# One of four token groups' mean and variance moved from VectorE to ScalarE in a fused layer norm, attention and feed kernel

**Trace summary.** The page is one execution under the profiler, slowest core; times in us unless marked ns, Lnnn a source line. Parts: engine busy times, 40 slices in busy tenths (PEclk is TensorE's granted clock), DMA queues, the critical chain, the costliest instruction groups (busy, mean ns, idle before and its releaser), DMA issues.

```text
span 424.8 us, 7806 instructions
## 1 busy us (share of the span) xinstructions
PE 394.7 (93%) x2285; PEld 232.4 (55%) x2285; DVE 384.2 (90%) x790; ACT 330.8 (78%) x532; POOL 382.0 (90%) x216
## 2 busy tenths in 40 slices
PE   3568789799999999999999999999999999999996
PEld 3334435355556665556555665665655566666664
DVE  2979899999999999999999999999999998888675
ACT  4649656988788888888788888888788888888650
POOL 1679597999999999999999999999999999999952
PEclk9757989999999999999999999999999999999999
DMA  7907249687787888777767788877775556668642
GB/s 221 288 23 149 51 99 218 140 169 189 178 169 181 198 197 192 152 162 184 176 167 178 176 194 198 187 156 173 176 173 128 129 131 135 150 148 150 148 100 99
DMA packets 167475, 68.27 MB, mean 161 GB/s; under 512 B 133280, under 2 KB 167456, under 8 KB 167456
## 3 DMA queue, kind: packets, MB, share of 16 engines
q1 hardware_dynamic: 167456, 68.04, 69.4%
HBM read 18.22 MB, written 16.78 MB: 82 GB/s over the span
## 4 chain that ended last, share of the span: by engine, by line
PE 73%; DVE 4%; POOL 2%; issue 1%; DVEq 0%; ACT 0%; POOLq 0%; ACTq 0%
PE product L456 13%; PE product L454 13%; PE product L455 13%; PE result_bank L493 6%; PE result_bank L472 6%; PE result_bank L474 6%; PE result_bank L473 6%; PE turned L456 3%; PE turned L454 3%; PE turned L455 3%; PE result_bank L466 3%; DVE sums L1146 1%; DVE pooled L1160 1%; POOL attn L916 1%; DVE xs L1175 1%
## 5 line engine op out<-in xcount | busy, mean ns | idle before, releaser
L454 PE MATMUL product<-z_turned,w_hi 128*128 128x512 f16 x320 | 123.5, 386 | 9.6 <-DVE w_lo L1033 4.7
L455 PE MATMUL product<-z_turned,w_hi 128*128 128x512 f16 x320 | 123.3, 385 | 0.0
L456 PE MATMUL product<-z_turned,w_lo 128*128 128x512 f16 x320 | 123.3, 385 | 0.0
L1146 DVE TENSOR_TENSOR_SCAN sums<-w,zero_bank 128x512 f32<-128x512 f32 x64 | 77.3, 1210 | 0.6 <-issue 0.6
L1160 DVE TENSOR_TENSOR_SCAN pooled<-keys,zero_bank 128x512 f32<-128x512 f32 x64 | 76.9, 1202 | 0.1
L908 POOL TENSOR_TENSOR keys<-keys,w 128x1024 f32<-128x1024 f32 x32 | 75.7, 2367 | 0.0
L641 ACT ACTIVATE w<-product,att_bias,att_scale 128x512 f32<-128x512 f32 x64 | 49.7, 776 | 27.8 <-PE product L456 25.7
L701 ACT ACTIVATE z<-xs,z_bias,rs 128x256 f32 (+1 forms) x124 | 69.4, 588 | 2.0 <-DVE z_bias L1133 2.0
L473 PE MATMUL result_bank<-w_hi,d_turned 128*128 128x256 f16 x256 | 69.8, 273 | 0.0
L474 PE MATMUL result_bank<-w_lo,d_turned 128*128 128x256 f16 x256 | 69.8, 273 | 0.0
L472 PE MATMUL result_bank<-w_hi,d_turned 128*128 128x256 f16 x256 | 69.8, 273 | 0.0
(11 more groups left out here) (115 smaller groups left out, 653.7 us busy)
## 6 DMA issues: line engine op xcount, KB each, us to landing
xs<-in_L_attn_hidden_states SPq DMA_DIRECT2D x32, 512.0 KB, 4.7
result<-xs SPq DMA_DIRECT2D x31, 512.0 KB, 5.0
d_turned<-d_parts SPq DMA_TRANSPOSE x32, 4.7
result<-xs SPq DMA_DIRECT2D x2, 256.0 KB, 2.2
z_turned<-z_parts SPq DMA_TRANSPOSE x31, 4.5
wka_nat<-in_L_attn_Wka SPq DMA_DIRECT2D x1, 256.0 KB, 3.0
w_nat<-in_L_attn_Wk SPq DMA_DIRECT2D x1, 256.0 KB, 5.6
w_nat<-in_L_ffn_weight SPq DMA_DIRECT2D x1, 256.0 KB, 7.0
```

Source lines behind the costliest of these rows:

```text
L454: pe.matmul(bank[:], w_hi[m][:, f, rows], turned[:, 0, :, f], start=(f == 0), stop=False)
L455: pe.matmul(bank[:], w_hi[m][:, f, rows], turned[:, 1, :, f], start=False, stop=False)
L456: last = pe.matmul(bank[:], w_lo[m][:, f, rows], turned[:, 0, :, f], start=False, stop=(f == H - 1))
L1146: dve.tensor_tensor_scan(sums[:, k % 2, h], w[:, k % 2, h], zeros, 0.0, ALU.add, ALU.add).then_inc(sum_done, 1)
```

**Timings so far.**

| what | value |
|---|---|
| time, median of three | 425.88 us (425.69 to 426.94) |
| profiled execution, own time and span | 426.67 us, 424.8 us |
| granted TensorE clock, mean of the span | 0.972 |
| busy over the span: TensorE, VectorE, ScalarE, GpSimd | 394.7, 384.2, 330.8, 382.0 us |
| busy from 100 to 400 us (300 us): TensorE, VectorE, ScalarE, GpSimd | 299.4, 285.2, 254.4, 294.5 us |
| granted TensorE clock from 100 to 400 us | 1.00 |
| bn_stats (L1077), bn_aggr (L1086) on VectorE, mean of one | 413 and 163 ns |

**Task.**

```python
def _layernorm(x, axis=-1, eps=1e-05):
    m = jnp.mean(x, axis=axis, keepdims=True)
    v = jnp.var(x, axis=axis, keepdims=True)
    return (x - m) / jnp.sqrt(v + eps)
...
    x = L0_attn_hidden_states
    xn = _layernorm(x, axis=-1)
    x = x + attn_ref(xn, ...) + ffn_ref(xn, ...)
...
# attn_ref: a second layer norm of xn, then
        keys = jnp.einsum('bsd,ed->bse', h, Wk) + bk
        values = jnp.einsum('bsd,ed->bse', h, Wv) + bv
        key_att = jnp.einsum('bsd,ed->bse', keys, Wka) + bka
        keys_weight = jnp.exp(key_att / jnp.sqrt(jnp.asarray(d_model, h.dtype)))
        keys_weight = keys_weight / jnp.cumsum(keys_weight, axis=1)
        pooled_keys = jnp.cumsum(keys_weight * keys, axis=1)
        return pooled_keys * values
# ffn_ref: xn quantised to a 6 bit grid in blocks of 32 features, times a quantised weight, plus a bias
```

**Patch.** From tile 8 on, VectorE reads only groups 0 to 2 of a tile. Group 3 is read by ScalarE twice: an Identity with an accumulated sum, a Copy that scales the sum to the mean, and a Square of (mean - x) with an accumulated sum. In the step that makes a group's coefficients VectorE waits for the last square, copies the four tiles' means into mean_var and scales the four sums of squares into it, and then goes on to the radicand. Counts of semaphores follow.

```diff
@@ -150,6 +150,9 @@
         x_sq = sb("x_sq", [P, GROUP, J])
         early = sb("early_mean_var", [P, GROUP, J, 2])
         unused = sb("unused", [P, 2, J, D], F16)
+        last_sum = sb("last_sum", [P, GROUP])
+        last_mean = sb("last_mean", [P, GROUP])
+        last_sq = sb("last_sq", [P, GROUP])
         rad_ln = sb("rad_ln", [P, 2, GROUP, J])
         rad = sb("rad", [P, 2, GROUP, J])
         rs_guess = sb("rs_guess", [P, 2, GROUP, J])
@@ -209,6 +212,8 @@
         aggr_done = sem("aggr_done")
         early_stat = sem("early_stat")
         early_taken = sem("early_taken")
+        last_stat = sem("last_stat")
+        last_taken = sem("last_taken")
         rad_step = sem("rad_step")
         half_done = sem("half_done")
         lnr_done = sem("lnr_done")
@@ -685,6 +690,39 @@
 
                     act.wait_ge(early_stat, made)
                     act.activation(early[:, t, :, 1], x_sq[:, t], ACT.Copy, scale=1.0 / D).then_inc(early_stat, 1)
+
+                def last_ready():
+
+                    if runs(n, AHEAD):
+                        wait(act, x_in[(k + AHEAD) % UNROLL], 16 * ((n + AHEAD) // UNROLL) + 16)
+                        if k % GROUP == 2 and k > 2:
+                            wait(act, last_taken, 2 * ((n - 2) // GROUP))
+
+                def last_sums():
+
+                    if runs(n, AHEAD):
+                        r = (k + AHEAD) % GROUP
+                        act.activation(unused[:, 0, r], xs[:, (n + AHEAD) % X_RING, J - 1], ACT.Identity,
+                                       accum_out=last_sum[:, r:r + 1]).then_inc(last_stat, 1)
+
+                def last_means():
+
+                    if runs(n, AHEAD):
+                        r = (k + AHEAD) % GROUP
+                        wait(act, last_stat, 3 * (n - 2) + 1)
+                        act.activation(last_mean[:, r:r + 1], last_sum[:, r:r + 1], ACT.Copy, scale=1.0 / D).then_inc(last_stat, 1)
+
+                def last_mean_made():
+
+                    if runs(n, AHEAD):
+                        wait(act, last_stat, 3 * (n - 2) + 2)
+
+                def last_squares():
+
+                    if runs(n, AHEAD):
+                        r = (k + AHEAD) % GROUP
+                        act.activation(unused[:, 1, r], xs[:, (n + AHEAD) % X_RING, J - 1], ACT.Square, scale=-1.0,
+                                       bias=last_mean[:, r:r + 1], accum_out=last_sq[:, r:r + 1]).then_inc(last_stat, 1)
 
                 def share(h):
                     if runs(n, 0):
@@ -790,8 +828,13 @@
                     guess(1)
                     take_keys(1)
                     log_sum(1)
+                    last_ready()
                     share(1)
+                    last_sums()
+                    last_means()
+                    last_mean_made()
                     take_value()
+                    last_squares()
                     normalise(0)
                     normalise(1)
                     normalise(2)
@@ -1073,7 +1121,7 @@
                         return
                     q, r = (t, t) if t is not None else (n + AHEAD, (k + AHEAD) % GROUP)
                     wait(dve, x_in[r % UNROLL], 16 * (q // UNROLL) + 16)
-                    for j in range(J):
+                    for j in range(J if t is not None else J - 1):
                         dve.bn_stats(bn[:, r % GROUP, j, :], xs[:, q % X_RING, j]).then_inc(bn_done, 1)
 
                 def tile_mean_var(t=None):
@@ -1081,14 +1129,21 @@
                         return
                     q, r = (t, t) if t is not None else (n + AHEAD, (k + AHEAD) % GROUP)
                     if t is not None or k == 2:
-                        wait(dve, bn_done, J * (q + 1 if q < 2 else q))
-                    for j in range(J):
+                        wait(dve, bn_done, J * (q + 1 if q < 2 else q) if q < 8 else 31)
+                    for j in range(J if t is not None else J - 1):
                         dve.bn_aggr(mean_var[:, r % GROUP, j, :], bn[:, r % GROUP, j, :]).then_inc(aggr_done, 1)
 
                 def take_early(t):
 
                     dve.wait_ge(early_stat, 4 * (t - 1))
                     dve.tensor_copy(mean_var[:, t], early[:, t]).then_inc(early_taken, 1)
+
+                def take_last():
+
+                    wait(dve, last_stat, 3 * (n - 1))
+                    dve.tensor_copy(mean_var[:, :, J - 1, 0], last_mean[:]).then_inc(last_taken, 1)
+                    dve.tensor_scalar(mean_var[:, :, J - 1, 1], last_sq[:], 1.0 / D, None, ALU.mult).then_inc(last_taken, 1)
+                    wait(dve, last_taken, 2 * ((n - 1) // GROUP))
 
                 def radicand(which):
                     if grouped(k) and runs(n, 3):
@@ -1099,7 +1154,9 @@
                                 wait(dve, aggr_done, J * (k + 3))
                                 wait(dve, early_taken, min(k + 2, 1))
                             else:
-                                wait(dve, aggr_done, J * (n + AHEAD))
+                                wait(dve, aggr_done, J * (n + AHEAD) if k == 1 else 3 * (n + 8) + 1)
+                                if k > 1:
+                                    take_last()
                             wait(dve, lnr_done, c)
                             dve.tensor_scalar(rad[:, 0, lo:hi], mean_var[:, lo:hi, :, 1], LN_EPS, None, ALU.add).then_inc(rad_step, 1)
                         else:
@@ -1140,7 +1197,7 @@
                 def sum_weights(h):
                     if runs(n, 0):
                         if h == 0 and k > 2 and runs(n, AHEAD):
-                            wait(dve, bn_done, J * (n + AHEAD))
+                            wait(dve, bn_done, 3 * (n + 8) + 1)
                         wait(dve, w_done, 2 * n + 1 + h)
                         wait(dve, share_done, 2 * (n - 2) + 1 + h)
                         dve.tensor_tensor_scan(sums[:, k % 2, h], w[:, k % 2, h], zeros, 0.0, ALU.add, ALU.add).then_inc(sum_done, 1)
```

**After the run.** The kernel now needs 0.53% more time.

| | before | after |
|---|---|---|
| time, median of six runs each, side by side | 425.77 us (425.06 to 426.94) | 428.60 us (427.31 to 429.15) |
| profiled execution, own time and span | 426.67 us, 424.8 us | 429.15 us, 427.4 us |
| VectorE busy from 100 to 400 us | 285.2 us | 279.0 us |
| ScalarE busy from 100 to 400 us | 254.4 us | 270.2 us |

The ratio after to before is 1.0053, 95% interval 1.0035 to 1.0071: slower by 2.8 us.

The account below looks back on a forecast made before the run. TensorE and GpSimd, almost without a gap from 100 to 400 us, were taken as the bound. Six groups at 0.4 us (2.4 us) plus 0.3 us in step 2 made 2.7 us slower: 428.5 us, range 425.5 to 431.3.

Parts of the forecast that it names:

- Time off VectorE is worth little by itself: From 100 to 400 us, time taken off VectorE gains at most GpSimd's 2.0 us of waits for ScalarE's value copy.
- 0.4 us on each of six groups: Delay from the coefficient step and the value copy in the step after: 0.4 us per four-tile group, 2.4 us in all.
- The chain inside the step: Coefficient step: sum and mean push the log, then square, copies, radicand (1.0 us later), pooled scan and attn (248.75 to 249.2).
- 0.3 us in step 2: Step 2: ScalarE's sum and mean go ahead of the value copy, costing 0.3 us.
- the forecast sum of 2.7 us: Whole kernel: 2.4 us over six groups plus 0.3 us in step 2, 2.7 us slower in all.
- ScalarE 96% busy: ScalarE's added reads and mean, 1.1 us a tile, were to make it 96% busy instead of 85%.
- The cost of the reads themselves: ScalarE's sum and squared read: starts 0.4 and 0.5 us apart, with a mean of about 0.2 us.
- The other way round: Earlier value copy, radicand's delay within slack, GpSimd's 2.0 us of waits gone: 424.6 us; faster was given 0.08.

**Why the prediction was right, and where its sizes were off.**

**The main cause.** 428.5 us was forecast. The kernel lost 2.8 us (428.60 against 425.77 us) because in the step that makes the coefficients of four tiles (the coefficient step, one in four) VectorE now waits for a square that ScalarE makes in the same step. VectorE runs in the order of its list, so the pooled scan (a running sum) behind the radicand comes 0.85 us later. GpSimd needs that scan for attn, the product of values and pooled keys that TensorE then transposes, and waits for it 0.89 us in the first group and 0.34 to 0.43 us in each of the five others. GpSimd and TensorE run almost without a gap and don't get that back: where nothing holds attn up it comes about 11.65 us after the one before, and the transposes are 11.69 to 11.73 us apart, so a delay of GpSimd shrinks by less than 0.1 us in a step. With all reads on ScalarE kept and only that wait taken away, the kernel took 426.75 us, 0.7 us above the 426.04 us of the kernel before beside it. With the square moved one instruction (0.5 us) later in ScalarE's list and the same work everywhere it took 431.57 us, and VectorE's waits for it doubled, from 2.9 to 5.8 us.

**Not the load on ScalarE.** ScalarE reading three tiles of four, all but the one of the coefficient step, took 425.21 us against 426.04 us before; reading that one alone took 430.53 us. One read in four, in the step that waits for it, cost 4.5 us (part of it in the step after, where VectorE with its full reads doesn't catch up); three in four, in the other steps, cost nothing.

**Time off VectorE is worth little by itself.** This was said from GpSimd's waits, 2.0 us from 100 to 400 us, as the bound of any gain, and no run goes against it. Where ScalarE read only the three other tiles, these waits fell to 1.6 us and the kernel came out 0.2% faster (ratio 0.9979, 0.9965 to 0.9994). In the kernel with the whole change the shorter VectorE work shows only as a loss that is smaller than it would be: in the kernel that reads on ScalarE in the coefficient step alone, the step after it took 12.41 us from transposes to transposes, in the kernel after 12.14.

**0.4 us on each of six groups.** From the first group to the end the transposes of the kernel after fell behind by 2.63 - 0.15 = 2.48 us, 0.41 a group; 2.4 us was forecast. About 0.27 of each comes in the coefficient step and most of the rest in the step after, where GpSimd waits for the value copy as it did before, but no longer has slack ahead of TensorE. The value copy is ScalarE's copy of the value product, which attn needs too. TensorE's transposes at the end of the coefficient step and of the step after it, in the kernel after:

```profile
251.88 1.06 PE L498 MATMUL result_bank<-ident,attn 128*128 128x128 f32 x8
...
264.02 1.06 PE L498 MATMUL result_bank<-ident,attn 128*128 128x128 f32 x8 [0.25 <-POOL attn L964]
```

The slack was smaller than forecast. Before, 0.27 us lay between the end of attn and the transposes, and the forecast took all of it as free. Where the transposes do wait for attn they start 0.14 us after its end (attn 262.60 + 1.28, transposes 264.02; and 250.47 + 1.27, 251.88), so only 0.13 us was free: in the coefficient step attn came 0.40 us later and the transposes 0.27.

**The chain inside the step** was right in its links. Its sizes differed. The step measured began 1.32 us later in the kernel after, which is taken off here; the log is ScalarE's second of the step, right ahead of the square:

| | forecast, us | measured, us |
|---|---|---|
| second log starts (244.50 before) | 245.1 | 244.78 |
| square read | 245.8 | 245.89 |
| radicand starts (245.43 before) | 246.4 | 246.28 |
| pooled scan starts (247.01 before) | 248.0 | 247.86 |
| attn starts (248.75 before) | 249.2 | 249.15 |

The log was pushed by half of the 0.6 us forecast: 0.38 of the 0.66 us that the sum and the mean add to the list fell into idle time ahead of it. From the log's start to the end of the square's accumulator read 1.11 us passed, where the forecast left 0.7: the square starts 0.52 us after the log and takes 0.50, and the read ends 0.09 us after it. From there to the radicand 0.39 us passed, where 0.6 was forecast for the copies. That these three errors nearly cancelled is luck.

**0.3 us in step 2.** GpSimd's attn of step 2 came 16.64 us after the one before it in the kernel before (it waited for the pooled scan) and 17.01 us in the kernel after, where it waits for the value copy, behind sum and mean. Before, then after:

```profile
51.91 1.27 POOL L916 TENSOR_TENSOR attn<-val,pooled 128x512 f32<-128x512 f32 x1 [5.07 <-ACT val L657]
...
68.55 1.28 POOL L916 TENSOR_TENSOR attn<-val,pooled 128x512 f32<-128x512 f32 x1 [2.87 <-DVE pooled L1160]
```

```profile
51.11 1.28 POOL L964 TENSOR_TENSOR attn<-val,pooled 128x512 f32<-128x512 f32 x1 [5.08 <-ACT val L662]
...
68.12 1.28 POOL L964 TENSOR_TENSOR attn<-val,pooled 128x512 f32<-128x512 f32 x1 [3.23 <-ACT val L662]
```

That is 0.37 us. The kernels in which ScalarE reads in step 2 all show 16.99 to 17.01 us, the one in which it doesn't 16.65. That the transposes at the start of step 4 were only 0.15 us later than before is chance: this profile had reached the transposes of step 2 0.79 us earlier than that of before (52.53 against 53.32), ahead of any instruction that changed, and in step 3 it lost 0.46 us (16.02 against 15.56 between transposes) with a lower granted clock (0.71 from 80 to 85 us, against 1.00). So that the forecast sum of 2.7 us comes within 0.1 us of the measured 2.8 is in part luck.

**ScalarE 96% busy** was wrong: it was 90% (270.2 of 300 us). The sum was off in itself: 1.1 us in each step of about 11.7 us is 9%, which on top of 85% makes 94%. The cost of the reads themselves was right:

```profile
L705 ACT ACTIVATE unused<-xs x24: 402/406/411, 66.5 to 338.1; 128x256 f16 x20, 128x256 f16<-128x256 f32 x4
...
L724 ACT ACTIVATE unused<-xs,last_mean x24: 494/497/499, 67.9 to 341.7; 128x256 f16 x20, 128x256 f16<-128x256 f32 x4
```

Starts behind them are 0.40 and 0.49 us apart, and the mean takes 0.19 to 0.26. Less came out than 94%, in part because the last tiles of the window have no statistics left to take (the reads end at 341.7 us), and the records of neighbouring instructions overlap, so durations can't simply be added. The Trainium skill (ScalarE: Activation LUTs, What ACT_TABLE_LOAD costs) gives an instruction with immediate scale and bias 186 ns + 0.833 ns per element and 93 ns more for a bias that is a column: by it an estimate of 399 and 492 ns for 256 elements. The trace agrees: 406 and 497 ns.

**The other way round**, that the delay stays within the slack and the waits for the value copy go, to 424.6 us, failed at the slack: GpSimd was ready to start attn 0.34 us before the scan let it, and the value copy still came 0.42 us late in the step after.

**What to carry to other kernels.**

When work moves to another engine, look for the first instruction that needs its result and what stands behind that instruction in the same in-order list; here a wait of 0.47 us for a tiny result held back a scan on which two full engines depend. Give the other engine only work whose result is wanted a step later: the same reads in the three other steps of four cost nothing. Where two engines run without a gap, a new wait of a few tenths in one step of four adds up to the end, and the starts of one instruction in each step, before against after, show it at once.

**What the runs showed of the hardware.**

The granted TensorE clock at the start of the steady part differed between executions with nearly the same TensorE work. Windows of five microseconds (start and end us, length, busy us and instructions of PE, PEld, DVE, ACT and POOL, granted clock as a share of 2.4 GHz, DMA share, GB/s), first of the kernel after, then of the kernel in which the coefficient step's own square is not waited for:

```profile
75.00:80.00 5.00, 2.51 (x12) 0.96 (x10) 4.65 (x5) 4.94 (x12) 5.00 (x4) 0.95 0.24 47
80.00:85.00 5.00, 5.00 (x30) 3.37 (x28) 4.87 (x12) 4.96 (x9) 4.87 (x4) 0.71 1.04 199
```

```profile
75.00:80.00 5.00, 2.44 (x13) 0.94 (x11) 4.16 (x5) 4.94 (x11) 5.00 (x3) 1.00 0.18 42
80.00:85.00 5.00, 4.68 (x34) 3.08 (x32) 4.93 (x11) 5.00 (x10) 4.87 (x4) 1.00 1.12 204
```

TensorE was about half busy in both from 75 to 80 us. Then the first had part of the next 5 us at the lower level, 1.2 GHz (0.71 on average) and the second none. The kernel in which ScalarE reads the three other tiles showed the low clock too (0.66), and the three remaining ones didn't (1.00). The transposes next behind this stretch started 0.73 and 0.74 us after the end of GpSimd's attn in the traces with the low clock, and 0.13 to 0.15 us after it in the four with the full one, where TensorE waited for it. So about half a microsecond of a single execution can come from there. What decides it wasn't tried. It may be a part of the 1.8 us between the fastest and the slowest execution of the kernel after; that isn't shown.
